# Adding weighted rows on VectorE before TensorE transposes their sums

### Which function is being tuned?

```python
offset = conv3x3(x, w_off, b_off)                 # 18 channels (27 with a mask)
y0, x0 = floor(py), floor(px)                     # py, px: pixel + tap + offset
for iy, ix in four corners of (y0, x0):
    wgt = (1 - abs(py - iy)) * (1 - abs(px - ix))  # 0 outside the image
    acc += wgt * x[:, iy, ix]
z = einsum('bckhw,ock->bohw', acc * mask, w)      # nine taps, 32 channels

x = x + relu(bn(deform(gn(x))))                   # L0
h = gelu(bn(deform1(gn(x))))                      # C1
x = x + gelu(bn(deform2(h)) + gn(x))              # C2
```

### What was edited?

After the products of three taps of a strip, VectorE adds rows 5 to 9 to rows 0 to 4 in place, and, one operation of the tile later, rows 3 and 4 to rows 0 and 1; three rows are left. For a half strip it adds rows 8 to 14 to rows 0 to 6 in one operation; eight are left. TensorE transposes and adds 3 rows where it took 10, and 8 where it took 15. Two semaphores carry the new order.

```diff
-WY = 10
+WY, HALF_ROWS, KEPT = 10, 5, 3
...
-WY1, BELOW1 = 15, 6
+WY1, KEPT1, BELOW1 = 15, 8, 6
...
                 def reduce_half(half, im, gr):
...
-                    pe.wait_ge(weighted1, 3 * (at + 1))
-                    for w in range(WY1):
+                    pe.wait_ge(folded1, at + 1)
+                    for w in range(KEPT1):
...
                 def reduce(now, b, gr):
...
-                    pe.wait_ge(weighted, 36 * (now.s.first + now.k) + 9 * b + 3 * gr + 3)
-                    for w in range(WY):
+                    pe.wait_ge(folded, 2 * (12 * (now.s.first + now.k) + 3 * b + gr) + 2)
+                    for w in range(KEPT):
...
+                def fold_rows(now, b, gr):
+                    dve.wait_ge(weighted, 36 * (now.s.first + now.k) + 9 * b + 3 * gr + 3)
+                    rows_ = PRODS[gr]
+                    nc.vector.tensor_tensor(out=rows_[:, 0:HALF_ROWS, :], in0=rows_[:, 0:HALF_ROWS, :], in1=rows_[:, HALF_ROWS:WY, :],
+                                            op=ALU.add).then_inc(folded, 1)
+
+                def fold_again(now, b, gr):
+                    dve.wait_ge(folded, 2 * (12 * (now.s.first + now.k) + 3 * b + gr) + 1)
+                    rows_ = PRODS[gr]
+                    nc.vector.tensor_tensor(out=rows_[:, 0:HALF_ROWS - KEPT, :], in0=rows_[:, 0:HALF_ROWS - KEPT, :],
+                                            in1=rows_[:, KEPT:HALF_ROWS, :], op=ALU.add).then_inc(folded, 1)
...
                         on.weight_rows(now, b, 0)
+                        on.fold_rows(now, b, 0)
                         on.scale(main, m, q, b)
+                        on.fold_again(now, b, 0)
...
                         on.weight_rows(now, b, 1)
+                        on.fold_rows(now, b, 1)
                         on.halve(main, m, b)
+                        on.fold_again(now, b, 1)
...
                         on.weight_rows(now, b, 2)
+                        on.fold_rows(now, b, 2)
                         on.sum_up(main, m, b)
+                        on.fold_again(now, b, 2)
...
+                def fold_half(half, im, gr):
+                    at = 6 * half.i + 3 * im + gr
+                    rows_ = PRODS1[half.seg.p][at % 2]
+                    dve.wait_ge(weighted1, 3 * (at + 1))
+                    nc.vector.tensor_tensor(out=rows_[:, 0:WY1 - KEPT1, :], in0=rows_[:, 0:WY1 - KEPT1, :], in1=rows_[:, KEPT1:WY1, :],
+                                            op=ALU.add).then_inc(folded1, 1)
...
                         on.weight_half(half, im, 3)
+                        on.fold_half(half, im, 0)
                         on.sum_up(main, m, b)
...
                         on.halve(main, m, b + 1)
+                        on.fold_half(half, im, 1)
                         on.weight_half(half, im, 7)
+                        on.weight_half(half, im, 8)
                         on.sum_up(main, m, b + 1)
-                        on.weight_half(half, im, 8)
+                        on.fold_half(half, im, 2)
```

More of the change, by code:

```diff
@@ L246, in build_program @@
         weighted = sem("weighted")
+        folded = sem("folded")
         xt_psum = sem("xt_psum")
@@ L264, in build_program @@
         weighted1 = sem("weighted1")
+        folded1 = sem("folded1")
         xt1_psum = sem("xt1_psum")
@@ L1181, in reduce_half @@
                     at = 6 * half.i + 3 * im + gr
-                    pe.wait_ge(weighted1, 3 * (at + 1))
-                    for w in range(WY1):
+                    pe.wait_ge(folded1, at + 1)
+                    for w in range(KEPT1):
                         last = nc.tensor.matmul(RED[1][0:TPG * C, gr * 128:(gr + 1) * 128],
                                                 PRODS1[half.seg.p][at % 2][:, w, :], IDENT[:, :],
-                                                start=(w == 0), stop=(w == WY1 - 1), is_transpose=True)
+                                                start=(w == 0), stop=(w == KEPT1 - 1), is_transpose=True)
                     last.then_inc(prod_used, 1)
@@ L1302, in reduce @@
                         pe.wait_ge(main.samp_ready, unit(now, b, 1) + 1)
-                    pe.wait_ge(weighted, 36 * (now.s.first + now.k) + 9 * b + 3 * gr + 3)
-                    for w in range(WY):
+                    pe.wait_ge(folded, 2 * (12 * (now.s.first + now.k) + 3 * b + gr) + 2)
+                    for w in range(KEPT):
                         last = nc.tensor.matmul(RED[1][0:TPG * C, gr * 128:(gr + 1) * 128],
                                                 PRODS[gr][:, w, :], IDENT[:, :],
-                                                start=(w == 0), stop=(w == WY - 1), is_transpose=True)
+                                                start=(w == 0), stop=(w == KEPT - 1), is_transpose=True)
                     last.then_inc(prod_used, 1)
```

### Where does the old version spend its time?

The page is one execution under the profiler, slowest core; times in us unless marked ns, Lnnn a source line. Parts: engine busy times, 40 slices in busy tenths (PEclk is TensorE's granted clock), DMA queues, the critical chain, the costliest instruction groups (busy, mean ns, idle before and its releaser), DMA issues. The chain is left out here.

```text
span 7111.1 us, 125383 instructions
## 1 busy us (share of the span) xinstructions
PE 6072.7 (85%) x47333; PEld 4816.2 (68%) x47333; DVE 4834.9 (68%) x11336; ACT 2206.4 (31%) x3376; POOL 5007.2 (70%) x4765
## 2 busy tenths in 40 slices
PE   6987888886787887888886888889989999998997
PEld 6875766765666766666764665567767776776775
DVE  7986777866676776777874554556767666765765
ACT  1222222222222222222222322234434443443442
POOL 0006777767777777777767777767777777777776
PEclk9997989987888987888987888889989998998998
DMA  4323333324333333333322322233333333333333
GB/s 145 102 84 110 98 95 110 108 80 126 90 96 92 100 87 95 95 93 94 106 84 78 80 73 66 64 95 89 90 78 97 92 84 92 89 88 78 91 86 74
DMA packets 364107, 653.45 MB, mean 92 GB/s; under 512 B 112008, under 2 KB 270744, under 8 KB 355608
## 3 DMA queue, kind: packets, MB, share of 16 engines
q0 software_dynamic: 152064, 311.73, 17.5%
q1 hardware_dynamic: 211480, 333.92, 15.2%
HBM read 599.16 MB, written 46.15 MB: 91 GB/s over the span
## 5 line engine op out<-in xcount | busy, mean ns | idle before, releaser
L877 POOL DMA_INDIRECT G<-table,IDX x4752 | 4993.1, 1051 | 2057.8 <-issue 1946.6
L2243 DVE TENSOR_TENSOR ARENA<-ARENA 128x288 f32<-128x288 f32 x3744 | 1429.8, 451 | 159.3 <-PE RED L1105 115.8
L2058 DVE TENSOR_TENSOR G<-G,W 128x1152 f32<-128x1152 f32 x460 | 624.7, 1358 | 603.5 <-DMA G<-table,IDX 601.6
L1105 PE MATMUL RED<-IDENT,ARENA 128*96 128x128 f32 x7344 | 901.1, 283 | 85.6 <-DVE ARENA L2243 85.0
L1497 ACT ACTIVATE SAMP<-RED 96x384 f32<-96x384 f32 x688 | 334.6, 486 | 1961.6 <-PE RED L1315 829.2
L1105 PEld LDWEIGHTS RED<-IDENT,ARENA 128*96 128x96 f32 x7344 | 834.5, 131 | 137.6 <-issue 127.0
L1296 PE MATMUL BTP<-PAD,ARENA 80*128 x2304 | 755.7, 452 | 69.2 <-DVE ARENA L2051 34.5
L1043 PE MATMUL OFFC<-PAD,ARENA 128*54 128x128 f32 (+1 forms) x10944 | 786.4, 305 | 27.5 <-ACT PAD L1397 15.4
L1043 PEld LDWEIGHTS OFFC<-PAD,ARENA 128*54 128x54 f32 (+1 forms) x10944 | 698.9, 139 | 141.6 <-issue 111.9
L1492 ACT ACTIVATE SAMP<-RED 96x384 f32<-96x384 f32 x528 | 256.8, 486 | 1650.0 <-PE RED L1193 748.2
L1174 PE MATMUL BTP<-X 80*128 80x480 f32 x960 | 497.2, 642 | 155.2 <-ACT X L1441 80.0
(11 more groups left out here) (215 smaller groups left out, 7811.6 us busy)
## 6 DMA issues: line engine op xcount, KB each, us to landing
ARENA<-wtab SPq DMA_DIRECT2D x208, 800.0 KB
G<-table,IDX POOLq DMA_INDIRECT x4752
ARENA<-xo SPq DMA_DIRECT2D x96, 720.0 KB
X<-xo SPq DMA_DIRECT2D x80, 360.0 KB
table<-TB SPq DMA_DIRECT2D x64, 384.0 KB, 2.7
X<-x SPq DMA_DIRECT2D x3, 3200.0 KB, 19.6
out<-X SPq DMA_DIRECT2D x20, 320.0 KB
wtab<-TB SPq DMA_DIRECT2D x16, 384.0 KB, 3.0
```

Source lines behind the costliest of these rows:

```text
L877: pool.indirect_dma_start(G[:, b, k, :], None, tables[seg.table], bass.IndirectOffsetOnAxis(ap=IDX[:, q, b * TAPS + k:b * TAPS + k + 1], a ...
L1105: last = nc.tensor.matmul(RED[b % 2][0:TPG * C, gr * 128:(gr + 1) * 128], PROD[gr][:, sft, :], IDENT[:, :], start=(sft == 0), stop=(sft == ...
L2058: nc.vector.tensor_tensor(out=slots, in0=slots, in1=WEIGHTS[q][:, b * TAPS:(b + 1) * TAPS, :].rearrange("p k s -> p (k s)").unsqueeze(2).t ...
L2243: last = nc.vector.tensor_tensor(out=PROD[gr][:, :, j * C:(j + 1) * C].rearrange("p (dy dx) c -> p dy dx c", dy=3), in0=win[:, gr:gr + 3, ...
```

### How long did it take before?

| | |
|---|---|
| Time, median of 3 | 7131.15 us (7130.26 to 7134.93) |
| The profiled execution's own time | 7112.91 us |
| Its span | 7111.1 us |
| TensorE matmul busy | 6072.7 us (85%) |
| TensorE weight load busy | 4816.2 us (68%) |
| VectorE busy | 4834.9 us (68%) |
| GpSimd busy | 5007.2 us (70%) |
| ScalarE busy | 2206.4 us (31%) |
| Granted TensorE clock, mean | 0.898 |

### Faster or slower?

The edit cost 1.5% of the run time.

The kernel became slower: 7237.97 us (median of 6 runs, 7228.76 to 7249.57) against 7133.04 us before on the same chip (6 runs), a ratio of 1.0147, 95% interval 1.0133 to 1.0162. The profiled execution after spans 7242.7 us, 131.6 more than the 7111.1 of before; the medians are 104.9 us apart, and single executions of one kernel spread over some 20 us.

The account below looks back on a forecast made before the run. GpSimd's gathers were taken to set the pace where the change acts, with VectorE a possible new limit. 7131 + 220 (gathers lengthened) - 50 (waits for sums) gave about 7300, taken a little lower: 7290 us, range 7110 to 7440.

Parts of the forecast that it names:

- TensorE's saved time: Strips and half strips: 5712 transposes removed at 0.130 us, about 740 us of TensorE, nearly all off the path.
- The additions take 0.66, 0.35 and 0.86 us: VectorE: 0.66 and 0.35 us in a strip, 0.86 in a half strip; about 580 us and about 205 us.
- Each microsecond of VectorE's work on SBUF costs GpSimd 0.28 us: Both stages: rate from gathers beside dense tiles; 785 us of additions cost GpSimd some 220 us.
- can turn into the limit: Rounds: VectorE goes from 33.3 to 45.3 of 47.5 us, with waits for TensorE's taps still between.
- Perhaps 50 of the 111 us of waits for sums go: GpSimd's waits for VectorE's sums: perhaps 50 of 111 us go, as TensorE is freed.
- the two terms: Of the sum: first, plus 220 us for lengthened gathers; second, minus 50 us for ended waits for sums.
- The first term: Plus 220 us: GpSimd's gathers lengthened by 785 us of VectorE's SBUF additions, at 0.28 us each microsecond.

### Why was the prediction right, and where its sizes were off?

The kernel was forecast at 7290 us, slower, and took 7238. The main cause of the measured 1.47% is that the additions lengthen GpSimd's gathers, which set the kernel's pace, while the work that they save TensorE was hardly on that pace. 4752 gathers grew from 4993.1 us to 5134.6, by 141.5 us, with the span growing by 131.6. The loss has two parts of different kinds.

- In the half strips the cause is the addition's second operand in SBUF. With the half strips' additions alone the kernel took 1.0096 of the time before; with each of them replaced by a reduction of one operand, as long (845 ns for 851) and in the same place, it took 0.998. (The reduction also writes less, but the products of the strips write as widely to SBUF, with one operand in PSUM, and held none of 620 gathers.) The trace shows how: a gather that starts while such an addition runs ends 0.81 to 0.82 us after the addition's end, where an undisturbed one takes 0.94 us. After the change 141 gathers began up to 0.7 us after one of the 240 additions, and all were held, for 75.0 us; of 168 that began so after a reduction, none was. The Trainium skill says on its page "SBUF — State Buffer", section "Who interferes with whom", that a VectorE instruction with two SBUF inputs contends with a GpSimd instruction that reads SBUF. The trace agrees, with these numbers; the GpSimd instruction here is a gather, which takes its row numbers from the SBUF tile `IDX`.
- In the strips the cause is VectorE's two added operations, by the time that they take rather than by what they read. With the strips' additions alone the kernel took 1.0085 of the time before, and with one-operand reductions in their place still 1.0076; with VectorE adding nothing and TensorE transposing only three rows, 0.999; with the reductions beside all ten transposes, 1.0125. So it is VectorE's added operations, 1.01 us (659 and 351 ns) per group of three taps, for the most part whatever their operands, and not TensorE's lower clock. VectorE's waits for landed gathers in the rounds fell from 274.2 us to 41.6. That it is the operations' length, and not the later start of the transposes that wait for them, is read from the traces alone: over 2100 us of the rounds VectorE's waits for TensorE fell from 382 us to 222.

Point by point:

- *GpSimd's gathers set the pace, and TensorE's saved time, about 740 us, is nearly all off the path.* Right about the path, and too large as a time: 5712 matmuls went as counted and the transposes fell by 595 us, but TensorE's busy time fell by 239.5 us only, as its other matmuls took longer (those of the strips' taps 507 ns for 451) while the mean granted clock fell from 0.898 to 0.852. Three rows transposed and nothing added gave back 0.1% in the strips, and eight rows beside a harmless VectorE operation 0.2% in the half strips.
- *The additions take 0.66, 0.35 and 0.86 us.* Right: 659, 351 to 366 and 850 ns.
- *Each microsecond of VectorE's work on SBUF costs GpSimd 0.28 us, so 785 us cost 220.* VectorE's SBUF work does lengthen gathers, but the term was too large: the gathers grew by 141.5 us, 0.18 per microsecond. One rate, taken from the dense tiles, was put on both stages, and it fits neither. It gives 57 us for the half strips' 205 us of additions and 162 for the strips' 580. Summed over the 80 tiles of the second convolution the gathers grew from 3114.9 us to 3212.4, 97.5 us; over the 52 tiles of the third, from 1878.1 us to 1922.3, 44.2 us. That the forecast came so near is in part luck: one stage was put too low, the other too high, and in the strips most of the loss does not hang on what the additions read.
- *VectorE goes to 45.3 of a round's 47.5 us and can turn into the limit.* Named, but not priced, and its added time was the cause in the strips. It is not busy throughout, though: measured, it goes to 159.06 of 178 us in the steady rounds between 6052 and 6230 us, which is 42.4 of 47.5 (consecutive operations overlap a little, so the sum of durations is too high).
- *Perhaps 50 of the 111 us of waits for sums go.* They fell by 16.9 us, from 111.3 to 94.4.

The sum, 7131 + 220 - 50, came to 7300 us and was given as 7290; with the two terms as measured it would have been 7131 + 141.5 - 16.9, about 7256, and the median was 7238. The first term was 78 us too large and the second 33, and they offset each other in part.

How VectorE's added time lengthens gathers that its new operations don't touch was read from the traces only. `scale` weights the corners that were gathered and `halve` adds the first of them; both read two operands from SBUF, and before the change they held gathers of the third convolution for 88.0 us. In the changed kernel they still held them for 86.7 us, and the new additions for 60.7 us beside them. With one-operand reductions in place of the strips' additions, which held none, `scale` and `halve` held gathers for 127.4 us. That they do so because they no longer start at the moment when their own gathers land, but wherever VectorE gets to them, is argued and was not tried by itself. The last five tiles of the third convolution's second pair of images are also slow in another way: they take 49.2 to 52.3 us after the change, 45.1 to 48.3 before, and all but 0.3 of the 14.9 us of waits for sums in the rounds lie in them or right behind them. These five tiles alone make up 20 of the 54 us by which the third convolution's gathers, from the first to the last, were slower. They are as slow with the strips' additions alone (48.9 to 52.3 us) and with one-operand reductions in their place (47.9 to 51.4), and not with three rows and no addition (45.4 to 47.3). Why that pair and not the others stays open.

### What carries over to other kernels?

Before work is moved from a full engine to one with a third of its time idle, look for the engine that hardly waits for either: here it was GpSimd, busy for only 70% but with little except its own issue between gathers, and the 5712 matmuls taken from TensorE were worth some 0.3% (0.2% in the half strips, 0.1% in the strips). Then ask what the receiving engine's operations read: in this kernel an operation with two operands in SBUF held the gathers that started beside it, one with a single operand or with one in PSUM did not. And idle time of an engine that waits for the gathers can be slack that the schedule lives on: with that spent, operations that held no gather cost 0.76% in the strips.

### What was not expected of the hardware?

- A gather that has begun before the addition is not always held: the one that had begun 0.22 us before an addition took 0.94 us. Twenty-nine others, with an addition that began 0.29 us in, were longer, but there `sum_up`, VectorE's last operation on a gathered unit, which also reads two operands from SBUF, had begun 0.07 us into the gather: 23 of them took 1.19 us and ended 0.82 us after `sum_up`, as a gather does that has waited an operation out. Six took 1.96 us and ended 0.82 us after the addition, as if they had waited out both.
- VectorE's additions were not slowed by it in turn: 659 ns beside gathers, against 653 ns for the reduction of the same size, and 850 against 845. Of the half strips' additions 105 began while a gather was under way, 0.1 us or more after its start and 0.3 us or more before its end; none took more than 0.855 us.
- In long stretches of the third convolution the gathers fall into one rhythm, 135 in 178 us at 137.16 us busy, in the window from 6230 to 6408 us before the change as after it, though VectorE was busy for 122.98 us of it before and for 156.47 after. In that window the gathers kept their rate; they lost it where the rounds had run faster before, as from 6764 to 6942 us, with 139 gathers before and 135 after.
